# Group norm and attention: small vectors loaded as rows, weight parts split straight from PSUM, and four V projections moved from the head into the first loop steps

**Trace summary.** How to read it: one execution, slowest core, us unless ns; L and a number is a source line. 1 busy time by engine, 2 the same in 40 slices (tenths; PEclk the granted TensorE clock), 3 DMA queues, 4 the chain that set the end, 5 groups by cost and what they waited for, 6 DMA issues and landing times.

```text
span 502.0 us, 12776 instructions; the slowest of 8 cores (496.0 to 502.0 us)
## 1 busy us (share of the span) xinstructions
PE 433.8 (86%) x5009; PEld 253.1 (50%) x5009; DVE 350.9 (70%) x687; ACT 364.6 (73%) x539; POOL 342.7 (68%) x304
## 2 busy tenths in 40 slices
PE   0205989887898899999999999999799999999976
PEld 0202444344464455656655566656455565565552
DVE  2456643698778977778786788877677877777622
ACT  1226242688788899898998889889798889878810
POOL 1014475675679998878887787777877767666831
PEclk9999999999899999999999999999899999999999
DMA  7914300196677678998987879789677899999983
GB/s 184 214 21 125 128 0 1 27 149 120 117 127 127 114 123 151 193 169 129 152 134 115 139 141 125 130 147 125 126 114 142 130 170 198 169 211 193 217 188 127
DMA packets 211898, 67.94 MB, mean 135 GB/s; under 512 B 204672, under 2 KB 204672, under 8 KB 211840
## 3 DMA queue, kind: packets, MB, share of 16 engines
q1 hardware_dynamic: 208624, 67.13, 73.8%
q10 hardware_dynamic: 3216, 0.01, 0.5%
HBM read 12.60 MB, written 4.19 MB: 33 GB/s over the span
## 4 chain that ended last, share of the span: by engine, by line
PE 57%; POOL 11%; DVE 10%; DMA 9%; ACT 4%; issue 3%; ACTq 2%; SPq 1%; DVEq 0%; POOLq 0%
PE FB L478 20%; PE SC L510 13%; PE AV L560 13%; PE TO L537 6%; POOL PHL L1104 5%; DMA bp<-in_L_conv_proj_b_dram 4%; DMA out_dram<-xres 3%; PE TO L478 3%; DMA xres<-in_x_dram 2%; DVE nmax L953 2%; ACT Pr L691 2%; ACTq L669 2%; PE TO L570 2%; POOL XN L1079 1%; POOL QK L1099 1%
## 5 line engine op out<-in xcount | busy, mean ns | idle before, releaser
L1104 POOL TENSOR_TENSOR PHL<-Pr,PHL 128x768 f16<-128x768 f32 x128 | 210.0, 1644 | 65.4 <-ACT PHL L702 64.9
L691 ACT ACTIVATE Pr<-SC,nbias,sscale 128x1024 f32<-128x1024 f32 (+1 forms) x154 | 160.4, 1059 | 45.4 <-DVE nbias L954 38.4
L953 DVE TENSOR_REDUCE nmax<-SC 128x1 f32<-128x1024 f32 x102 | 124.5, 1220 | 43.1 <-PE SC L510 41.7
L702 ACT ACTIVATE PHL<-Pr 128x768 f16<-128x768 f32 x128 | 108.1, 844 | 4.1
L510 PE MATMUL SC<-QK 64*128 64x512 f16 x768 | 106.7, 383 | 1.4 <-ACT Pr L691 1.2
L560 PEld LDWEIGHTS AV<-V,PTD 128*128 128x128 f16 x2304 | 87.5, 98 | 31.0 <-DVE on L974 1.6
L560 PE MATMUL AV<-V,PTD 128*128 128x65 f16 (+1 forms) x2304 | 91.3, 194 | 2.6 <-DVE on L974 1.5
L478 PE MATMUL FB<-XN,Wqkv 128*128 128x512 f16 x360 | 90.7, 380 | 1.2 <-DVE yf L942 0.7
L966 DVE TENSOR_TENSOR PTE<-TO,PTE 128x256 f16<-128x256 f32 x128 | 53.6, 418 | 26.2 <-ACT PTE L708 25.1
L537 PE MATMUL TO<-id,Pr 128*128 128x128 f32 x256 | 54.0, 293 | 8.3 <-DVE PTE L966 4.3
L537 PEld LDWEIGHTS TO<-id,Pr 128*128 128x128 f32 x256 | 27.2, 141 | 50.5 <-issue 35.0
(11 more groups left out here) (132 smaller groups left out, 448.7 us busy)
## 6 DMA issues: line engine op xcount, KB each, us to landing
xc<-in_x_dram SPq DMA_DIRECT2D x8, 512.0 KB, 5.9
xres<-in_x_dram SPq DMA_DIRECT2D x16, 256.0 KB, 3.8
out_dram<-xres SPq DMA_DIRECT2D x16, 256.0 KB, 3.6
QK<-in_L_conv_qkv_w_dram SPq DMA_DIRECT2D x6, 512.0 KB, 15.0
PTD<-PHL SPq DMA_TRANSPOSE x128, 3.9
xc<-in_L_conv_proj_w_dram SPq DMA_DIRECT2D x1, 1024.0 KB, 7.8
bq<-in_L_conv_qkv_b_dram ACTq DMA_DIRECT2D x6, 1.0 KB, 15.0
gwb<-in_L_conv_gn_w_dram ACTq DMA_DIRECT2D x1, 2.0 KB, 5.3
```

Of the source, the lines that this page charges most:

```text
L691: ins = nc.scalar.activation(Pr[:, n % 2, cols], banks, ACT.Exp, bias=nbias[:, n % 4:n % 4 + 1], scale=sscale[:, 0:1])
L702: nc.scalar.activation(PHL[:, n % NPHL, HI], Pr[:, n % 2, 0:DC], ACT.Copy).then_inc(ph_done, 1)
L953: chain(v.tensor_reduce(nmax[:, q:q + 1], scores_of(n)[0][1], AX.X, ALU.max, negate=True))
L1104: v.tensor_tensor(PHL[:, n % NPHL, LO], Pr[:, n % 2, 0:DC], PHL[:, n % NPHL, HI], ALU.subtract).then_inc(pl_done, 1)
```

**Timings so far.**

| | us |
|---|---|
| median of three timed runs | 503.5 (502.85 to 503.83) |
| the profiled execution, by its own time | 503.96 |
| span of its slowest core, which the profile shows | 502.0 |
| spans of the eight cores | 496.0 to 502.0 |
| busy in the span: PE | 433.8 (86%) |
| ACT | 364.6 (73%) |
| DVE | 350.9 (70%) |
| POOL | 342.7 (68%) |

**Reference program.**

```python
x: (16, 512, 32, 32) f32; N_HEADS = 8, N_GROUPS = 32; t = 1024
xn = group_norm(x) * gn_w[:, None] + gn_b[:, None]
qkv = jnp.einsum('oc,bct->bot', qkv_w, xn) + qkv_b[:, None]
q, k, v = jnp.split(qkv.reshape(b * N_HEADS, 3 * c // N_HEADS, t), 3, axis=1)
weight = softmax(einsum('bct,bcs->bts', q * scale, k * scale), axis=-1)
a = jnp.einsum('bts,bcs->bct', weight, v)
out = x + jnp.einsum('oc,bct->bot', proj_w, a.reshape(b, c, t)) + proj_b[:, None]
```

**Patch.** The small vectors (group norm weight and bias, both projection biases) are loaded as 24 rows of 128 by six DMAs and turned by one TensorE transpose, in place of nine DMAs that write one element for each partition. The largest scale of the normalised input is computed apart from that of the V weights. Image 0's high parts are made by ScalarE straight from x with scale and bias, beside VectorE's scaled copy. Weight blocks in the head use four score banks; ScalarE writes the high part from PSUM and VectorE the low part from PSUM, with no scaled copy and no GpSimd. The output projection's weights are loaded, summed, turned and split in the head, and leave image 1's loop. The last four V projections of image 0 leave the head and are loop fillers, one for each of steps 0 to 3, and the q/k pieces of image 0 behind them follow more closely. The scaled copy `yf` has two slots. Image 1's statistics and normalisation go by half chunks (512 columns), at other steps, and GpSimd's three rounds of the inverse root go to three steps.

The diff, cut to its core (order of the tables, TensorE's head, the small vectors, the parts, VectorE's head):

```diff
-STAT_STEPS = [2, 4, 6, 8]
-MEAN_STEP = 11
-VAR_STEP = 15
-RSQRT_STEP = 16
-NORM_STEPS = [18, 20, 22, 24]
-PARTS_STEPS = [20, 22, 24, 28]
+STAT_STEPS = [1, 3, 4, 6, 7, 8, 10, 11]
+MEAN_STEP = 15
+VAR_STEP = 19
+RSQRT_STEPS = [20, 21, 22]
+SLOPE_STEP = 23
+NORM_STEPS = [25, 27, 29, 30, 32, 34, 35, 37]
...
-HEAD_FILLERS = (w_items("v", range(8, 12)) + v_items(0, 0, 4) + w_items("qk", (4, 0)) + v_items(0, 4, 5)
-                + w_items("qk", (5, 1)) + v_items(0, 5, 6) + w_items("qk", (6, 2)) + v_items(0, 6, 7)
-                + w_items("qk", (7, 3)) + v_items(0, 7, 8) + qk_items(0, 0) + qk_items(0, 1)[:1])
+V_BLOCKS = w_items("v", range(8, 12))
+QK_BLOCKS = w_items("qk", (4, 0, 5, 1, 6, 2, 7, 3))
+P_BLOCKS = w_items("p", range(12, 16))
+V0, QK00 = v_items(0, 0, 8), qk_items(0, 0)
+HEAD_FILLERS = (V_BLOCKS + V0[0:4] + QK_BLOCKS[0:4] + QK_BLOCKS[4:6]
+                + QK_BLOCKS[6:8] + QK00[0:1] + P_BLOCKS[0:1] + QK00[1:2] + P_BLOCKS[1:2]
+                + QK00[2:3] + P_BLOCKS[2:3] + QK00[3:4] + P_BLOCKS[3:4] + qk_items(0, 1)[:1])
 LOOP_FILLERS = [
-    spread(qk_items(0, 1)[1:], 0, [3, 3, 4])
-    + spread(qk_items(0, 2), 10, [3, 4, 4, 3])
+    spread(V0[4:8], 0, [1])
+    + spread(qk_items(0, 1)[1:], 4, [3])
+    + spread(qk_items(0, 2), 13, [3, 2, 3, 3])
     + spread(qk_items(0, 3) + v_items(1, 0, 5), 24, [3, 2])
     + spread(qk_items(1, 0) + v_items(1, 5, 8), 47, [3, 2, 3, 2, 2, 2, 3]),
-    spread(qk_items(1, 1) + qk_items(1, 2), 0, [3, 2, 3, 2, 3, 2, 3, 3])
-    + spread(w_items("p", range(12, 16)), 21, [1])
-    + spread(qk_items(1, 3), 25, [2, 3, 2, 2])
+    spread(qk_items(1, 1) + qk_items(1, 2) + qk_items(1, 3), 0, [3, 3, 3, 3, 3, 3, 3, 2, 3, 3, 3, 2])
     + spread(proj_items(0, 0) + proj_items(0, 1), 34, [3, 2, 3, 3])
...
+def head_bank(F):
+    if FILLERS[F][0] == "w":
+        return "SC", W_BEFORE[F] % 4
+    return "FB" if QKV_BEFORE[F] % 2 == 0 else "TO", 0
...
-        yf = sb("yf", [P, HALF], F32)
+        yf = sb("yf", [P, 2, HALF], F32)
...
+        wpn = PTD[:].rearrange("p a b c t -> p (a b c t)").bitcast(F32)[:, 0:4 * C] \
+            .rearrange("p (m c) -> p m c", c=C)
...
-            return Pr[:, 1, 0:HALF] if F < len(HEAD_FILLERS) and F % 2 else yf[:]
+            return yf[:, QKV_BEFORE[F] % 2, :]
...
+            sp.dma_start(wpn, proj_w.rearrange("(m p) c -> p m c", p=P)).then_inc(wp_loaded, 16)
...
-                if n == WP_LOAD_STEP:
-                    for kc in range(KC):
-                        sp.wait_ge(xn_done[kc], 2)
-                    sp.dma_start(wpn, proj_w.rearrange("(m p) c -> p m c", p=P)).then_inc(wp_loaded, 16)
...
+            pe.wait_ge(vecs_loaded, 6 * 16)
+            nc.tensor.transpose(VECS_TURNED, vec_rows[:], id32[0:24, 0:24]).then_inc(vecs_turned, 1)
+            tops_to_row(IN_TOPS)
+            tops_to_all(IN_TOPS)
             group_average(0, 0)
             group_average(0, 1)
             for F, item in enumerate(HEAD_FILLERS):
-                wait(pe, y_done, F - 1)
+                wait(pe, y_done, user_of_bank_ahead(F) + 1)
                 if item == ("v", 0, 0, 0):
-                    pe.wait_ge(filler_out, 4)
+                    pe.wait_ge(y_done, 4)
                 if item[0] == "qk" and item[3] == 0:
-                    pe.wait_ge(filler_out, QKV_BEFORE[NUMBER["w", "qk", item[2], 0]] + 1)
-                filler(item, bank=HEAD_BANKS[F % 2])
-                if F == V_TOPS_AFTER:
+                    pe.wait_ge(y_done, NUMBER["w", "qk", item[2], 0] + 1)
+                filler(item, bank=head_bank_of(F))
...
-            for part, vec in enumerate((gn_w, gn_b)):
-                act.dma_start(gwb[:, part, :], vec.rearrange("(m p) -> p m", p=P), allow_slow_non_contiguous=True) \
-                    .then_inc(gn_loaded, 16)
-            b_rows = qkv_b.rearrange("(q a k r) -> a k r q", a=2, k=3, r=D)
-            for kind in (2, 1, 0):
-                for a in range(2):
-                    act.dma_start(bq[a * D:(a + 1) * D, kind * 4:kind * 4 + 4], b_rows[a, kind],
-                                  allow_slow_non_contiguous=True).then_inc(bias_loaded, 16)
-            act.dma_start(bp[:], proj_b.rearrange("(m p) -> p m", p=P), allow_slow_non_contiguous=True) \
-                .then_inc(bias_loaded, 16)
+            rows = vec_rows[:].rearrange("p (a r) -> p a r", a=2)
+            act.dma_start(vec_rows[16:20, :], gn_w.rearrange("(m p) -> m p", p=P)).then_inc(vecs_loaded, 16)
+            act.dma_start(vec_rows[20:24, :], gn_b.rearrange("(m p) -> m p", p=P)).then_inc(vecs_loaded, 16)
+            b_rows = qkv_b.rearrange("(q a k r) -> k q a r", a=2, k=3, r=D)
+            for kind in range(3):
+                act.dma_start(rows[kind * 4:kind * 4 + 4], b_rows[kind]).then_inc(vecs_loaded, 16)
+            act.dma_start(vec_rows[12:16, :], proj_b.rearrange("(m p) -> m p", p=P)).then_inc(vecs_loaded, 16)
...
+            def normalised_hi_from_x(kc):
+                act.wait_ge(norm_ready, 1)
+                nc.scalar.activation(XN[:, 0, HI, kc, :], xc[:, kc, :], ACT.Identity, bias=shift[:, kc:kc + 1],
+                                     scale=slope[:, kc:kc + 1]).then_inc(xh_done, 1)
...
+            def w_parts_hi(item, bank):
+                _, kind, m, _ = item
+                act.wait_ge(filler_psum, NUMBER[item] + 1)
+                if kind == "v":
+                    act.wait_ge(w_scales_ready, 1)
+                else:
+                    act.wait_ge(w_scales_ready, 2)
+                W, c = w_of(m)
+                k = scale_of(m)
+                nc.scalar.activation(W[:, HI, :, c * P:(c + 1) * P], bank.rearrange("p (k c) -> p k c", c=P),
+                                     ACT.Identity, scale=w_scale[:, k:k + 1]).then_inc(w_hi, 1)
...
+            def vecs_taken():
+                dve.wait_ge(vecs_turned, 1)
+                v.tensor_copy(vecs[:], VECS_TURNED).then_inc(vecs_ready, 1)
...
+            def w_parts_lo(item, bank):
+                _, kind, m, _ = item
+                dve.wait_ge(w_hi, W_BEFORE[NUMBER[item]] + 1)
+                W, c = w_of(m)
+                cols = slice(c * P, (c + 1) * P)
+                k = scale_of(m)
+                v.scalar_tensor_tensor(W[:, LO, :, cols], bank.rearrange("p (k c) -> p k c", c=P),
+                                       w_scale[:, k:k + 1], W[:, HI, :, cols], ALU.mult, ALU.subtract) \
+                    .then_inc(y_done, 1)
...
+            def half_moments(X, kc, half):
                 dve.wait_ge(xc_loaded[kc], X * 16 + 16)
-                for k in range(2):
-                    chain.later(v.bn_stats(halves[:, kc, 6 * k:6 * k + 6], xc[:, kc, k * HALF:(k + 1) * HALF]))
+                chain.later(v.bn_stats(halves[:, kc, 6 * half:6 * half + 6],
+                                       xc[:, kc, half * HALF:(half + 1) * HALF]))
...
+            def normalised_from_x(kc):
+                dve.wait_ge(norm_ready, 1)
+                v.tensor_scalar(head_y[kc], xc[:, kc, :], slope[:, kc:kc + 1], shift[:, kc:kc + 1],
+                                ALU.mult, ALU.add).then_inc(xy_done, 1)
+            def normalised(k):
+                kc, half = k % KC, k // KC
+                cols = slice(half * HALF, (half + 1) * HALF)
+                dve.wait_ge(norm_ready, 2)
+                v.tensor_scalar(xc[:, kc, cols], xc[:, kc, cols], slope[:, kc:kc + 1], shift[:, kc:kc + 1],
                                 ALU.mult, ALU.add).then_inc(xy_done, 1)
...
+            vecs_taken()
+            in_tops_ready()
             for kc in range(KC):
-                channel_moments(0, kc)
+                for half in range(2):
+                    half_moments(0, kc, half)
+                channel_moments(kc)
+                if kc == 0:
+                    tops_of_all_rows(IN_TOPS)
+                if kc == 1:
+                    in_scales()
             group_mean(0)
             group_variance(0)
             inverse_std()
-            tops_ready(V_TOPS)
+            slopes()
+            normalised_from_x(0)
+            v_tops_ready()
+            normalised_from_x(1)
             tops_of_all_rows(V_TOPS)
+            normalised_from_x(2)
             v_scales()
-            slopes()
-            for kc in range(KC):
-                normalised(0, kc)
+            normalised_from_x(3)
             for F, item in enumerate(HEAD_FILLERS):
                 if item == ("v", 0, 0, 0):
-                    for kc in (1, 2, 3):
-                        dve.wait_ge(xh_done, kc + 1)
-                        v.tensor_tensor(XN[:, 0, LO, kc, :], xc[:, kc, :], XN[:, 0, HI, kc, :], ALU.subtract) \
-                            .then_inc(xn_done[kc], 1)
+                    dve.wait_ge(xh_done, KC)
+                    dve.wait_ge(xy_done, KC)
+                    v.tensor_tensor(XN[:, 0, LO, 3, :], head_y[3], XN[:, 0, HI, 3, :], ALU.subtract) \
+                        .then_inc(xn_done[3], 1)
                     v_result_scales()
```

(144 more changed lines are left out.)

169 lines of the change are left out of this document (79 added, 90 removed).

**Forecast.** The prediction took the small vectors' transfers to bound the head and TensorE the loop: 503.5 - 20 (head) + 6.4 (V projections) - 8 (image 1) - 1 (half chunks) = 481 us, rounded from 480.9, range 474 to 490.

**Effect.** New time over old: 0.9716, so faster.

The kernel after the change took 489.3 us (median of four runs, 489.0 to 490.1), the kernel before 503.7 us beside it; the ratio is 0.9716, interval 0.9694 to 0.9738. The change made it 14.3 us faster. The forecast was 481 us, with 474 to 490 as the range. An execution in which the cores of one die show a lower granted clock takes some per cent longer and is left out of every time here; the last experiment had only such ones (cores 4 to 7 at about 0.91), so its time is read from its cores 0 to 3.

The account below looks back on a forecast made before the run.

Parts of the forecast that it names:

- The head: Before the loop: small vectors as rows end the wait, first scores near 71 us instead of 90.63, 20 us saved.
- Two terms inside it: Head: V projections begin near 31 us instead of 45.17; about 40 us from there to the first scores.
- Four V projections in the loop: Image 0's loop: they add 10.4 us on TensorE, idle time takes up 4, 6.4 us lost.
- The strongest way to the other side: Loop: one-step V fillers wait for each other's hand-over, four cost 32 us not 6.4, time near 506; slower 0.04.
- Image 1: Image 1's loop: four weight blocks of 1.12 us leave with most of 3.7 us idle, 8 us saved.
- The step that failed: Image 0's loop: image 1's half chunks smooth it by perhaps 1 us, counted as a gain.

Follow-up runs that it names:

- the last experiment: Kernel after, with VectorE's statistics of x chunks 0 and 1 moved ahead of the small vectors' copy: 482.5 us against 485.8, cores 0 to 3 alone.

**Why the prediction was right in its direction and too hopeful in its size.**

**Main cause of the 14.3 us.** The largest gain is the head, 20.3 us shorter: 9.1 us from the small vectors as rows, and 10.6 us from four V projections moved out, all of which the loop paid back. The largest loss, about 10 us, is an order of steps in image 0's loop. In full: (1) The small vectors as rows: added alone to the kernel before they shortened the head by 9.1 us and the kernel took 493.3 us. (2) The output projection's weights out of image 1's loop, and its q/k pieces spread over the room: steps 64 to 100 took 101.3 us in place of 109.4, 8.1 us less; neither was run by itself. (3) What else changed in image 0's loop, the statistics of image 1 by half chunks at other steps and the second slot of `yf` above all: with the four V projections and the q/k pieces back as before the change, steps 0 to 16 took 43.2 us, where the kernel before took 48.6. Over all of image 0's loop about 6 us are left of it. This is worked out: with the parts of image 1 a step later steps 0 to 64 took 198.2 us, of which the V projections are 11.2, and the kernel before took 193.0. The two were not run apart. (4) Four V projections out of the head, 10.6 us there, and 11.2 us more in the loop. (5) Against the gains, image 1's parts in the very step of their scaling: with the parts a step later the kernel took 479.3 us in place of 489.3 and steps 0 to 64 took 9.8 us less, so that this ordering alone cost about 10 us.

**The head, right in its sum.** The forecast said that the vectors' last DMA, at 28.98 us, was the wait, that VectorE had had the root since 20.80 us, and that the first scores would come at 71 us, 20 us earlier. They came at 69.78 us, 20.9 us earlier on the profiled cores, and the median to the first step fell by 20.3 us. Two terms inside it were off and cancelled. The V projections were to start near 31 us and started at 35.04, for VectorE now waits for the turned vectors until 12.49 us before it touches x, and its root comes at 24.8 us; with two chunks' statistics moved into that wait the start was 31.59 us. Between the first V projection and the first scores lie 34.7 us where 40 were forecast: the 12 weight blocks were put at 1.12 us each, 13.4 us together, and their own time on TensorE was 6.9 us. The 1.12 us is that of one block of image 1's loop, at 353.83 us, which ran at a granted clock of 0.50 behind a wait; the other three there took 0.60 to 0.66 us. The 2.6 us for a projection held, but the row that it was read from, 12 matmuls in 5.11 us, is one projection and not two: the first of a series, behind which the others follow at 2.6 us. After the change the first took 5.17 us, at a granted clock of 0.50 from 35 to 39 us; in the kernel before the profile has 1.00 there, and why the first is slow in that kernel stays open.

The projection's weights added 2.29 us of row sums on VectorE and four blocks in the head. That the parts straight from the banks paid for these is worked out (84.2 us up to the first step with only the vectors as rows, less 10.6 for the V projections, is 73.6, and 73.0 was measured), not run by itself.

On the vectors the Trainium skill, in "DMA: Bandwidth & Descriptors" under "Rules for kernel authors", says that a last dimension that is not contiguous becomes one descriptor for each element. The trace agrees: 3,216 packets on that queue before, for 3,072 elements, and 60 after.

**Four V projections in the loop, a term too small.** The forecast let TensorE's idle time in image 0's loop take up 4 of the projections' 10.4 us, which left 6.4 us lost. It took up none: put back into the head they cost it 10.6 us and gave the loop 11.2 us back, and that kernel took 488.1 us. Over steps 0 to 16 TensorE idled 3.8 us with them in the head and 4.2 us with them in the loop. That the loop up to step 28 grew by 6.5 us after the change, next to the 6.4 forecast, is luck: 11.2 us for the projections and 3.1 us for the first two waits of image 1's half chunks (see below), less about 8 us from the rest of the change, which nobody had counted: image 1's work at other steps, some of it only moved behind step 28, and the second slot of `yf`. Whether the move is worth nothing with the parts a step later too was not run; the two costs lie in different steps, up to 24 and from 24 on. Steps 0 to 8 took 27.4 us, and 21.0 with the four back in the head. TensorE's timeline after (start us, us, instruction, out<-in, count, idle time before) shows how:

```profile
75.49 2.75 PE L505 MATMUL FB<-Wqkv,XN 128*128 128x512 f16 x12
78.17 0.82 PE L537 MATMUL SC<-QK 64*128 64x512 f16 x6
78.92 0.44 PE L564 MATMUL TO<-id,Pr 128*128 128x128 f32 x2
79.20 2.75 PE L505 MATMUL FB<-Wqkv,XN 128*128 128x512 f16 x12
...
86.63 1.03 PE L505 MATMUL FB<-XN,Wqkv 128*128 128x512 f16 x4
89.93 0.71 PE L587 MATMUL AV<-V,PTD 128*128 128x65 f16 x18 [2.28 <-POOL V L1176]
```

With a whole projection in each, the steps run back to back on TensorE, 3.71 us from one to the next: TensorE's gaps were 3.0 us over all eight steps with the four in the head, and once they are full each step grows. Then the first weighted sum, which reads V of all eight blocks, waits 2.28 us for GpSimd's low part of the last projection, one step before. From 91 to 94 us the granted clock averaged 0.52 (1.00 in the 16 us before), so that it was mostly at 1.2 GHz of its two levels of 1.2 and 2.4 GHz, and the four filler matmuls at 92.31 us took 1.91 us where those at 86.63 took 1.03. So the idle time filled in these steps was opened again behind them.

**The strongest way to the other side did not come.** It said that each one-step V filler would wait for the one before, as the weight blocks of image 1's loop had, where a block and its step took 11 us instead of 3, and that this would cost 8 us each. The same timeline shows no wait of one filler for the other: bank FB and `yf` come free in time, and `yf` has two slots now. Only the weighted sum behind them waited, once. The 11 us were a misreading too. In the kernel before they reach from 353.83 to 364.86 us, the start of the next q/k piece, and hold three blocks and three steps:

```profile
353.83 1.12 PE L453 MATMUL FB<-id,xc 128*128 128x128 f32 x4 [1.79 <-DVE yf L936]
...
357.68 0.60 PE L453 MATMUL FB<-id,xc 128*128 128x128 f32 x4
...
361.51 0.66 PE L453 MATMUL FB<-id,xc 128*128 128x128 f32 x4 [1.37 <-DVE yf L936]
```

By the marks of the steps the dearest step with a block took 5.0 us (median of the cores) and its like after the change 2.7. At that price four waits are worth some 9 us and not 32, an estimate.

**Image 1, right in its sum.** Forecast were 8 us saved, 4.5 of the four weight blocks' own work and 3.5 of the waits around them; measured were 8.1. TensorE's busy time bears the two parts out. The stretch from step 64 to step 100 on the slowest core, before and then after (us, TensorE busy, weight load, VectorE, ScalarE, GpSimd, granted clock, DMA share, GB/s):

```profile
287.94:397.59 109.65, 105.96 (x1342) 64.43 (x1343) 85.70 (x169) 96.95 (x141) 86.74 (x72) 0.98 0.82 130
```

```profile
281.94:383.23 101.29, 101.29 (x1323) 61.46 (x1323) 80.36 (x154) 94.39 (x137) 82.02 (x68) 1.00 0.89 143
```

Idle time fell by 3.7 us and busy time by 4.7. The size of a block was off all the same: four took 3.0 us together, and the matmuls next to the one at the low clock took longer too (18 of the weighted sum 1.19 us in place of 0.71). Of the 8.1 us only 3.9 lie in steps 84 to 90, where the blocks had stood; the rest is in the steps around them, over which the q/k pieces now spread more thinly.

**The step that failed: image 1's half chunks.** The forecast saw halves of the same work and gave them 1 us of gain. It did not read the two tables of steps side by side: before, scaling stood at steps 18, 20, 22, 24 and the parts at 20, 22, 24, 28, so the data were always ready; after, both stand in one list. Engines run in order, so ScalarE stood still in front of the exponentials until VectorE had been through its own part of the step: 10.6 us in eight waits, and the loop's other engines behind it. Steps 16 to 36 took 73.3 us in place of 61.8. With the parts one step later they took 62.6, and the converse edit on the kernel before, 18, 20, 22, 24 for both, brought four such waits of 7.3 us together and 509.0 us. The half chunks themselves did smooth image 0's loop, by more than the 1 us forecast if most of the 6 us worked out above is theirs, which stays open. What the forecast lacked is the 10 us of the hand-over; added to its 481 us they make 491, and 489.3 was measured. That 481 is so near the 479.3 us without this hand-over is in part luck: the V projections cost the loop 4.8 us more than forecast, and the half chunks and `yf` gave about 5 us more. And the measured time lies inside the range, 0.7 us from its end, but the range had no room kept for this wait.

**The sum by stages.** Medians in us: head -20.3, steps 0 to 16 +3.3, steps 16 to 36 +11.5, image 1 to step 100 -8.1, the rest within 0.1. Together -13.6, against -14.3 timed. By cause the +14.8 of image 0's loop are +11.2 of the V projections, +9.8 of the hand-over and about -6 of the rest.

**What to carry to other kernels.**

When a producer and a consumer on two in-order engines are moved, compare their step numbers, not only their sizes: here a step of distance cost nothing, and its loss cost 10 us through eight waits of 1.3 us on average in front of ScalarE's exponentials. Work moved from a head into a loop's first steps is won only as far as the limiting engine has gaps there: here TensorE had 3.0 us in eight steps for pieces of 2.6 us each, and nothing was won. Whether finer pieces would have fitted was not tried. A cost read from one row of a chain should be held against the other rows of its kind: the block of 1.12 us was one of four, and the only one at the low clock. A wait for small data belongs behind the work that does not need it, as in VectorE's head here (3.3 us).

**What the runs showed of the hardware that was not expected.**

- Nine DMAs of 12 KB in all, written element by element, delayed the big loads beside them: ScalarE read the v weights first at 19.53 us with them and at 16.99 us with six row DMAs in their place, nothing else changed (18.4 and 15.9 us on the median of the cores).
- VectorE's scaling of one half chunk (128x512, f32) took 537 to 1,805 ns for the same form, with a median of 1,085 ns where it stood in the same step as the parts and 650 ns where these came a step later; the timelines show GpSimd at work in the long ones. That the two engines hold each other up there is an inference, not tried alone.
- TensorE's granted clock was low after two short waits in a nearly full loop. After the wait of 2.28 us that ended at 89.93 us it averaged 0.52 from 91 to 94 us, and in the kernel before, after a wait of 1.79 us for a weight block, it was 0.50 from 353.8 to 356.2 us: the turn of that block (four f32 128x128 transposes) took 1.12 us, and the other three there 0.60 to 0.66 us.
